# Pairs of exponential tiles added by the DMA queue in the two attentions

### Which function is being tuned?

```python
# layer 0: causal self attention plus cross attention to the context, then a feed forward
att = einsum('bhqd,bhkd->bhqk', q, k) * scale               # 1024 x 1024, causal
y = einsum('bhqk,bhkd->bhqd', softmax(where(causal, att, -inf)), v)
attc = einsum('bhqd,bhkd->bhqk', qc, kc) * scale            # 1024 x 2048
y = y + einsum('bhqk,bhkd->bhqd', softmax(attc), vc)
x = x + (y @ Wp + bp)
h = gelu(layernorm(x) @ W1[7] + b1[7])
x = x + (h @ W2[7] + b2[7]) * softmax(layernorm(x) @ Wr.T)[:, 7:8]
# layer 1: cross attention to the context, then a product in int8
x = x + (softmax(qh @ kh.T * scale) @ vh) @ Wo + bo         # 1024 x 2048
x = x + int8_product(layernorm(x), rhs)                     # rounded to +-127 per row and column
```

### What does the change do?

In cross chunks, pairs of neighbouring tiles get buffers of their own. When the values' product of the later tile is done, GpSimd issues a DMA that adds the first tile of the pair into the second, and VectorE adds the second to `acc` seven steps after its turn. The pairs are (2, 3), (7, 8), (12, 13) in each chunk of the second attention but its last, and (2, 3), (7, 8) in the first chunk of each cross unit of the first attention. In those chunks TensorE sums tile 11 alone; in the other cross chunks it sums 10, 11 and 13. The buffers used in turn go from 8 to 7 in the first attention and to 5 in the second. The conversion to float16 (`high_part`) goes from ScalarE to VectorE, the work after a chunk comes later, and `rcp` shares the buffer `den`. The loads of the last stage's first inputs go to the buffers of a segment of the attention and are issued after the last unit but one; the key and query buffers are allotted 128 partitions.

```diff
@@ -36,15 +36,16 @@
 INT8_MAX, ROUND = 127.0, 1.5 * 2.0 ** 23
-PE_SUMS = (5, 9, 13)
+PE_SUMS, PE_SUMS_LAST = (11,), (10, 11, 13)
+PAIR_LATER = 7
 HALVES = [slice(0, CH // 2), slice(CH // 2, CH)]
...
-LAG_COPIED, LAG_TURNED, LAG_INVERTED, LAG_SPREAD = (1, 1), (1, 3), (2, 4), (3, 5)
-LAG_SCALED, LAG_WHOLE, LAG_HIGH, LAG_LOW = (4, 6), (5, 7), (10, 11), (11, 12)
-LAG_LOADED, LAG_LOADED_AHEAD, LAG_STORED = 2, 20, 13
+LAG_COPIED, LAG_SUMMED, LAG_TURNED, LAG_INVERTED, LAG_SPREAD = (1, 1), (0, 6), (1, 9), (2, 10), (3, 11)
+LAG_SCALED, LAG_WHOLE, LAG_HIGH, LAG_LOW = (4, 12), (5, 13), (6, 14), (7, 15)
+LAG_LOADED, LAG_LOADED_AHEAD, LAG_STORED = 2, 20, 15
 BELOW = -1e13
@@ -784,7 +785,11 @@
                     masked = seg.causal and kt >= 4 * qc
-                    adder = "pe" if m in (PE_SUMS_CAUSAL if seg.causal else PE_SUMS) and len(kts) > 4 and cut == 0 else "dve"
+                    ahead = qc + 1 < QC or w + 1 < len(units) and not units[w + 1][0].causal
+                    joined = pairs if ahead and not seg.causal else ()
+                    direct_sums = PE_SUMS_CAUSAL if seg.causal else PE_SUMS if ahead else PE_SUMS_LAST
+                    adder = "pe" if m in direct_sums and len(kts) > 4 and cut == 0 else "dve"
+                    adder = "moved" if m in [a for a, _ in joined] else "late" if m in [b for _, b in joined] else adder
                     adder = adder if m else "none"
@@ -809,12 +813,33 @@
-        pt = s.sb("pt", [P, depth, HPG, CH], F32)
+        late_at = {t + PAIR_LATER: t for t in range(S) if steps[t][5] == "late"}
+        turn = {}
+        for t in range(S + PAIR_LATER):
+            if t < S and steps[t][5] == "dve":
+                turn[t] = len(turn) + 1
+            if t in late_at:
+                turn[late_at[t]] = len(turn) + 1
+        slot, before, holder, in_ring, pair_of, pair_use, pair_uses = [], [], {}, 0, {}, {}, [0] * len(pairs)
+        for t in range(S):
+            if steps[t][5] == "moved":
+                pair_of[t] = pair_of[t + 1] = sum(pair_uses) % len(pairs)
+                pair_uses[pair_of[t]] += 1
+                pair_use[t] = pair_use[t + 1] = pair_uses[pair_of[t]]
+            if steps[t][5] in ("moved", "late"):
+                k = depth + 2 * pair_of[t] + (steps[t][5] == "late")
+            else:
+                k, in_ring = in_ring % depth, in_ring + 1
+            slot.append(k)
+            before.append(holder.get(k))
+            holder[k] = t
...
+        own = depth + 2 * len(pairs) - len(spare)
+        pt = s.sb("pt", [P, own, HPG, CH], F32)
         acc = s.sb("acc", [P, 2, HPG, CH], F32)
...
         inv = s.sb("inv", [P, CH // BLOCK], F32)
-        rcp = s.sb("rcp", [P, CH], F32)
         t_out = s.sb("t_out", [P, slots, CH], F32)
@@ -826,14 +851,15 @@
         stored = [s.sem(f"stored{k}") for k in range(slots // QC)]
+        paired = [s.sem(f"paired{k}") for k in range(len(pairs))]
...
-            return pt[:, i % depth]
+            return pt[:, slot[i]] if slot[i] < own else spare[slot[i] - own]
...
-            return added(i + (steps[i][5] == "none"))
+            return turn[i + (steps[i][5] == "none")]
@@ -881,6 +907,12 @@
+                def load_first(w):
+                    wait_alone(sp, s.sp_passed, pv_done, ends[w])
+                    for k, sem in enumerate(stored):
+                        sp.wait_ge(sem, 32 * len(range(k, stores(w - 1), len(stored))))
+                    product.load_first(sp, io, scr)
...
                 for k, seg in enumerate(segments):
@@ -888,11 +920,9 @@
                 work += [(load_at(w), load, w) for w in range(len(units)) if uses[w]]
+                if product:
+                    work.append((ends[-2] + LAG_LOADED, load_first, len(units) - 2))
                 for _, do, w in sorted(work, key=lambda x: x[0]):
-                    if product and do is store and stores(w) == HG + 1:
-                        for k, sem in enumerate(stored):
-                            sp.wait_ge(sem, 32 * len(range(k, HG, len(stored))))
-                        product.load_first(sp, io, scr)
                     do(w)
@@ -950,7 +980,7 @@
                     if cols.start == 0:
-                        pe.wait_ge(add_done, 2 * added(chunks[c][3] - 1))
+                        pe.wait_ge(add_done, 2 * max(turn[t] for t in range(chunks[c][2], chunks[c][3]) if t in turn))
                         if opened(c):
@@ -968,7 +998,7 @@
-                at, rest = schedule([(first_part, lag(0, 0)), (second_part, lag(0, HALF_LATER))])
+                at, rest = schedule([(first_part, lag(*LAG_SUMMED)), (second_part, lag(0, LAG_SUMMED[1] + HALF_LATER))])
                 for u in range(LEAD):
@@ -989,34 +1019,30 @@
-                def high_part(c):
-                    if not unit(c).final:
-                        return
-                    k = outs(c) - 1
-                    if with_self:
-                        act.wait_ge(y_full, k + 1)
-                    else:
-                        act.wait_ge(fin_done, c + 1)
-                    v = k // QC
-                    if k % QC == 0 and v >= len(stored):
-                        act.wait_ge(stored[v % len(stored)], 32 * (v // len(stored)))
-                    act.activation(yh[:, k % slots, :], t_out[:, k % slots, :], ACT.Copy).then_inc(yh_done, 1)
...
-                at, rest = schedule([(copy_output, lag(*LAG_COPIED)), (high_part, lag(*LAG_HIGH))])
+                at, rest = schedule([(copy_output, lag(*LAG_COPIED))])
                 for u in range(U):
...
                     cut = steps[i][3]
-                    if pair == 0 and i >= depth:
-                        before = i - depth
-                        act.wait_ge(pv_done, before + 1 + (HALF_LATER if steps[before][5] == "pe" else 0))
-                        if steps[before][5] != "pe":
-                            act.wait_ge(add_done, 2 * consumed(before))
+                    if pair == 0 and before[i] is not None:
+                        old = before[i]
+                        act.wait_ge(pv_done, old + 1 + (HALF_LATER if steps[old][5] == "pe" else 0))
+                        if steps[old][5] == "moved":
+                            act.wait_ge(paired[pair_of[old]], 16 * pair_use[old])
+                        elif steps[old][5] != "pe":
+                            act.wait_ge(add_done, 2 * consumed(old))
                     act.wait_ge(qk_done, u + 1)
...
                 rest()
...
+            @block.gpsimd
+            def _(pool):
+                for t in range(S):
+                    if steps[t][5] == "late":
+                        pool.wait_ge(pv_done, t + 1)
+                        pool.dma_start(out=exps(t), in_=exps(t - 1), accum_op=ALU.add).then_inc(paired[pair_of[t]], 16)
@@ -1034,16 +1060,20 @@
                             dve.tensor_copy(a[:, :, 0:cut], other[:, :, 0:cut]).then_inc(edge_done, 1)
+                    if steps[i][5] == "late":
+                        dve.wait_ge(paired[pair_of[i]], 16 * pair_use[i])
                     for pair in range(2):
...
                         dve.wait_ge(exp_done, 2 * i + pair + 1)
-                        if added(i) > 1:
-                            dve.wait_ge(add_done, 2 * (added(i) - 2) + pair + 1)
+                        if turn[i] > 1:
+                            dve.wait_ge(add_done, 2 * (turn[i] - 2) + pair + 1)
                         dve.tensor_tensor(a[:, heads, cut:CH], other[:, heads, cut:CH], p[:, heads, cut:CH], ALU.add).then_inc(add_done, 1)
...
                     dve.wait_ge(den_done, c + 1)
+                    if c:
+                        dve.wait_ge(fin_done, c)
                     dve.transpose(den[:], pden[:]).then_inc(den_read, 1)
@@ -1053,7 +1083,7 @@
                     dve.wait_ge(inv_done, c + 1)
-                    dve.transpose(rcp[:].rearrange("p (k r) -> p k r", r=BLOCK),
+                    dve.transpose(den[:].rearrange("p (k r) -> p k r", r=BLOCK),
                                   inv[:].unsqueeze(2).to_broadcast([P, CH // BLOCK, BLOCK])).then_inc(rcp_done, 1)
@@ -1061,7 +1091,7 @@
                     dst = t_out[:, (outs(c) - 1) % slots, :] if unit(c).final else y_self[:, chunks[c][1], :]
-                    dve.tensor_tensor(dst, o[:, c % 2, :], rcp[:], ALU.mult).then_inc(fin_done, 1)
+                    dve.tensor_tensor(dst, o[:, c % 2, :], den[:], ALU.mult).then_inc(fin_done, 1)
@@ -1069,6 +1099,19 @@
                         dve.tensor_tensor(t_out[:, k % slots, :], t_out[:, k % slots, :], y_self[:, chunks[c][1], :], ALU.add).then_inc(y_full, 1)
...
+                def high_part(c):
+                    if not unit(c).final:
+                        return
+                    k = outs(c) - 1
+                    if with_self:
+                        dve.wait_ge(y_full, k + 1)
+                    else:
+                        dve.wait_ge(fin_done, c + 1)
+                    v = k // QC
+                    if k % QC == 0 and v >= len(stored):
```

(36 more changed lines are left out.)

### What did one profiled run look like?

How to read it: one execution, slowest core, us unless ns; L and a number is a source line. 1 busy time by engine, 2 the same in 40 slices (tenths; PEclk the granted TensorE clock), 3 DMA queues, 4 the chain that set the end, 5 groups by cost and what they waited for, 6 DMA issues and landing times. The chain is left out here.

```text
span 2302.9 us, 51395 instructions
## 1 busy us (share of the span) xinstructions
PE 2076.9 (90%) x22252; PEld 892.5 (39%) x22252; DVE 1609.9 (70%) x1928; ACT 1415.6 (61%) x1691; POOL 225.4 (10%) x238
## 2 busy tenths in 40 slices
PE   6996999399999999999769898999669999999986
PEld 3443444134443444443334444444324334434332
DVE  4555544399999999999745333331359999999967
ACT  3222322199999999999632212121169999999935
POOL 2332222000000000000012120201000000000003
PEclk9998999699999999999979999999879999999998
DMA  5556432434044044031043101000152222243031
GB/s 164 201 193 205 146 110 92 123 76 96 14 107 107 12 98 107 27 83 48 30 137 109 55 19 55 19 19 19 56 122 62 69 58 49 48 123 70 11 119 73
DMA packets 158078, 191.89 MB, mean 83 GB/s; under 512 B 17577, under 2 KB 120241, under 8 KB 156818
## 3 DMA queue, kind: packets, MB, share of 16 engines
q1 hardware_dynamic: 157842, 188.50, 29.0%
HBM read 116.89 MB, written 71.50 MB: 82 GB/s over the span
## 5 line engine op out<-in xcount | busy, mean ns | idle before, releaser
L1015 ACT ACTIVATE att_pt<-att_sc 128x1024 f32<-128x1024 f32 (+1 forms) x1216 | 1097.8, 1043 | 30.5 <-PE att_sc L922 20.4
L1042 DVE TENSOR_TENSOR att_acc<-att_acc,att_pt 128x1024 f32<-128x1024 f32 (+3 forms) x816 | 893.7, 1155 | 16.2 <-ACT att_pt L1015 16.2
L918 PE MATMUL att_sc<-keys_ctx_q,keys_ctx_k 97*32 97x512 f16 x8192 | 548.3, 382 | 53.4 <-DMA keys_ctx_q<-M 47.7
L936 PE MATMUL att_po<-att_pt,keys_ctx_v 128*32 128x512 f32 x4096 | 529.1, 592 | 0.0
L918 PEld LDWEIGHTS att_sc<-keys_ctx_q,keys_ctx_k 97*32 97x32 f16 x8192 | 211.6, 96 | 499.6 <-issue 268.2
L936 PEld LDWEIGHTS att_po<-att_pt,keys_ctx_v 128*32 128x32 f32 x4096 | 123.5, 110 | 100.5 <-issue 0.6
L1042 DVE TENSOR_TENSOR att_acc<-att_pt 128x1024 f32<-128x1024 f32 (+1 forms) x96 | 108.9, 1175 | 74.5 <-ACT att_pt L1015 74.5
L947 PE MATMUL att_pden<-att_pt,const_ones 128*32 128x256 f32 x1600 | 125.1, 388 | 0.0
L1503 DVE TENSOR_TENSOR ffn_htl<-ffn_h,ffn_hth 128x512 f16<-128x512 f32 x64 | 48.5, 765 | 100.6 <-POOL ffn_hth L1434 100.6
L1508 DVE SCALAR_TENSOR_TENSOR ffn_tmp<-ffn_main,ffn_b 128x512 f32<-128x512 f32 x16 | 11.1, 691 | 130.1 <-PE ffn_main L163 130.1
L1370 ACT ACTIVATE ffn_h<-ffn_main,ffn_b 128x512 f32<-128x512 f32 x64 | 43.7, 687 | 91.9 <-PE ffn_main L163 84.1
(11 more groups left out here) (238 smaller groups left out, 2663.1 us busy)
## 6 DMA issues: line engine op xcount, KB each, us to landing
VC<-ctx_v SPq DMA_DIRECT2D x16, 1024.0 KB, 4.2
keys_ctx_v<-VC SPq DMA_DIRECT2D x16, 1024.0 KB, 8.1
keys_ctx_k<-KH SPq DMA_DIRECT2D x32, 384.0 KB, 9.6
KH<-ctx_kh SPq DMA_DIRECT2D x16, 512.0 KB, 3.0
KL<-ctx_kl SPq DMA_DIRECT2D x16, 512.0 KB, 4.1
keys_ctx_q<-QH SPq DMA_DIRECT2D x64, 128.0 KB, 9.7
ffn_w<-in_L_ffn_W_dram SPq DMA_DIRECT2D x8, 1024.0 KB, 5.8
keys_ctx_k<-KL SPq DMA_DIRECT2D x16, 384.0 KB, 9.3
```

The costliest lines, as they stand in the source:

```text
L918: mm = pe.matmul(sc[keys, 2 * (u % SLOTS) + h, cut:CH], seg.k[:, kt // TT, head, kt % TT * P + band * D:kt % TT * P + (band + 1) * D], seg ...
L936: mm = pe.matmul(po[part, cut:CH], seg.v[:, kt, part], exps(i)[:, h, cut:CH], start=first, stop=last, skip_group_check=True)
L1015: act.activation(exps(i)[:, 2 * pair:2 * pair + 2, cut:CH], sc[:, 2 * (u % SLOTS):2 * (u % SLOTS) + 2, cut:CH], ACT.Exp, scale=EXP_SCALE). ...
L1042: dve.tensor_tensor(a[:, heads, cut:CH], other[:, heads, cut:CH], p[:, heads, cut:CH], ALU.add).then_inc(add_done, 1)
```

### What were the times without the change?

| | |
|---|---|
| median of 3 runs | 2303.7 us (2300.29 to 2304.27) |
| profiled execution, its own time | 2304.66 us |
| span of its profile | 2302.9 us |
| TensorE (PE) busy | 2076.9 us, 90% |
| VectorE (DVE) busy | 1609.9 us, 70% |
| ScalarE (ACT) busy | 1415.6 us, 61% |
| GpSimd (POOL) busy | 225.4 us, 10% |
| exponentials, line 1015 | x1216, 1097.8 us busy |
| adds of tiles, line 1042 | x816 and x96, 893.7 and 108.9 us busy |
| sums of tiles on PE, line 947 | x1600, 125.1 us busy |
| mean granted TensorE clock | 0.959 |

### Did it help?

Run time went up by 2.9%.

The changed kernel takes 2369.34 us (median of 4 runs, 2365.08 to 2371.79) against 2303.39 us before on the same chip: a ratio of 1.0287, 95% interval 1.0271 to 1.0302, so it is 66 us slower. Its profiled execution has a span of 2363.4 us.

A forecast was written before the change was run, and what follows sets the result against it. TensorE was taken to bound both attentions, ScalarE close behind. Fifteen second-attention chunks at 0.9 us (13.5) plus eight first-attention chunks at about 0.7 (5.5) gave 19 us off: 2285 us, range 2268 to 2320.

The forecast's parts named there:

- The sum for the second attention: Second attention: TensorE relieved 1.8 us a chunk, ScalarE limits, chunk 31.2 to 30.3 us; fifteen chunks at 0.9, 13.5 us gained.
- The sum for the first attention: First attention: eight chunks gain about 0.7 us each, as ScalarE is not relieved there; 5.5 us in all.
- one add less: VectorE, per changed chunk: one add fewer (two halves of 1.15 us), one conversion of 0.64 us more; 1.7 us freed.
- The way to slower that was named, late additions: Queue additions land late during operand loads; VectorE waits 12 us, 3 reach ScalarE in some 16 units; about 2350 us; slower 0.24.
- the 13 us of seven steps: Queue additions stay off the path if landing within seven steps, some 13 us; nearest 1 MB loads took 8.4 and 12.7 us.

### Why was the prediction wrong?

The prediction was 2285 us, 19 us faster; the kernel takes 2369.3 us, 66 us slower, and lies outside the range of 2268 to 2320.

**Main cause.** In each cross unit of the first attention TensorE now stops for 7 us (8 waits, 55.6 us) ahead of its first direct sum in the second chunk, until VectorE has transposed the denominators of the chunk before. Two parts of the change meet there. The work after a chunk was placed later, and the direct sums moved from tiles 5, 9 and 13 to 10, 11 and 13, so the transposition stands behind nine adds of 2.3 us; and the pairs shifted two adds of the first chunk from its front, where VectorE then idled 5.8 us, to its last six steps, so that VectorE enters these nine adds late. Neither alone makes the long wait. With the pairs kept and the work after a chunk four steps earlier in the first attention the kernel took 2299.7 us (2300.9 before on the same chip). With the late placement kept and no pairs in the first attention the wait shrank to 0.5 us and the kernel took 2313.8 us in one run; that is 23 us above the 2290.4 us of the kernel whose first attention was put back (the conversion stayed on VectorE), so the late placement and the moved direct sums have a cost of their own, and the pairs on top of them brought the rest. With everything kept and one or two adds of the first chunk given to TensorE it took 2350.9 and 2327.8 us, and the waits fell from 55.6 to 39.0 and 14.6 us.

**Chunk by chunk.** The time of a chunk, from the start of ScalarE's copy of the output before it to that of its own, shows where each kernel gains and loses in the first attention (us, from the traces; the causal chunk is the one of 4 steps, and the one of 8 steps took 14.7 in all of them, 11.8 where it was the last):

| kernel | first cross chunk | second cross chunk | causal chunk | first to last copy |
|---|---|---|---|---|
| before | 31.9 | 31.5 | 6.7 | 643.5 |
| changed | 30.5 | 39.7 to 43.0 | 6.7 | 713.5 |
| changed, work after a chunk four steps earlier | 30.2 | 32.0 to 33.0 | 7.8 to 8.4 | 649.6 |
| changed, no pairs there, 8 buffers, sums 10, 11, 13 in every cross chunk | 32.9 | 33.0 | 6.7 | 662.6 |
| changed, one add given to TensorE | 30.9 | 35.4 to 40.6 | 6.7 | 699.0 |
| changed, two adds given to TensorE | 31.8 | 33.8 to 39.9 | 6.7 | 668.9 |
| first attention put back, conversion left on VectorE | 31.4 | 31.5 | 6.8 | 640.2 |

So the pairs did speed up the chunks that have them, by 1.4 us each, of which 0.5 are there too with the conversion moved and the rest put back. The chunks behind them, in which the prediction had nothing to count, lost 8 to 11 us each. With the transposition earlier the second cross chunks and the short causal chunks still lost what the first ones gained, which is why the pairs earn nothing there.

**What is beyond the waits.** The stretch with the first attention in it grew by 69.3 us, 13.7 more than the waits. Behind a wait the matmuls run slower for a while. The windows view of the changed kernel, around one wait (columns: PE, weight loads, DVE, ACT, POOL busy, granted clock, DMA share, GB/s):

```profile
580.00:600.00 20.00, 19.76 (x272) 6.71 (x268) 20.00 (x20) 19.81 (x23) 0.00 (x0) 1.00 0.54 112
600.00:607.50 7.50, 0.67 (x16) 0.10 (x4) 7.50 (x8) 2.34 (x3) 0.00 (x0) 0.72 0.00 0
607.50:615.00 7.50, 7.45 (x92) 2.96 (x96) 6.00 (x7) 3.88 (x4) 0.00 (x0) 0.82 0.01 2
615.00:630.00 15.00, 14.62 (x288) 6.67 (x284) 11.28 (x17) 12.36 (x17) 0.00 (x0) 1.00 0.01 3
```

The granted clock is full, 2.4 GHz, before; in the stretch in which TensorE stands still it has fallen (0.72 in the mean), it is 0.82 in the next 7.5 us of work, so part of that ran at 1.2 GHz, and it is full again after. The Trainium skill, TensorE: Matmul & The Clock Gate, in the section on the HAM clock gate, has it that the throttled state is the default and that activity releases it; the trace agrees: an idle engine lost its clock (0.72) and regained it under work (1.00). The clock fell so around all eight waits of the changed kernel; its mean over the first two of these chunks is 0.91 and 0.92. The kernel with two adds given to TensorE shows what that costs. Two of its second cross chunks, one with a wait of 4.5 us and one with a wait of 1.4:

```profile
750.20:790.10 39.90, 35.45 (x508) 13.69 (x504) 34.63 (x34) 30.07 (x34) 0.00 (x0) 0.91 0.24 51
...
843.30:877.20 33.90, 32.55 (x508) 13.33 (x504) 31.93 (x32) 30.05 (x33) 0.00 (x0) 1.00 0.27 56
```

The clock fell in the one and not in the other. The wait was 3.1 us longer and the chunk 6.0 us, so some 3 us went with the clock (an estimate from these two chunks; no run kept the wait and the clock apart). While TensorE lay still in the changed kernel the DMA engines were idle too (share 0.00), so it was not transfers that it waited for.

**The sum for the second attention: mechanism right, but the last chunk left out.** The prediction said that TensorE, relieved of two sums a chunk, would hand the limit to ScalarE, and that a chunk would fall from 31.2 to 30.3 us. From 1860 to 2160 us the changed kernel ran 316 exponentials, the full-size ones of `att_pt` and of the lent buffer together:

```profile
L1034 ACT ACTIVATE att_pt<-att_sc 128x1024 f32<-128x1024 f32 x296 | 276.4, 1092 | 1.2
...
L1034 ACT ACTIVATE keys_q<-att_sc 128x1024 f32<-128x1024 f32 x20 | 19.6, 1050 | 0.0
```

That is 300 / 316 x 32 = 30.4 us a chunk, 0.8 us less; 15 chunks would give 12 us. The stage became only 5.9 us shorter. The rest went in its last chunk, which the prediction took as unchanged. It has no pairs, and direct sums at 10, 11 and 13 like the second chunks of the first attention; TensorE waits 4.0 us for the transposition there as well. Its time, between the last two copies of an output, was 29.2 us and is 36.1 us. Before, then in the changed kernel:

```profile
2166.09 0.60 ACT L990 ACTIVATE att_o<-att_po 128x512 f32<-128x512 f32 x1 [0.62 <-PE att_po L936]
2195.26 0.60 ACT L990 ACTIVATE att_o<-att_po 128x512 f32<-128x512 f32 x1 [2.25 <-PE att_po L936]
```

```profile
2221.07 0.60 ACT L1020 ACTIVATE att_o<-att_po 128x512 f32<-128x512 f32 x1 [0.19 <-PE att_po L966]
2257.14 0.60 ACT L1020 ACTIVATE att_o<-att_po 128x512 f32<-128x512 f32 x1 [2.36 <-PE att_po L966]
```

By itself this part of the change is still a gain: with the first attention put back the kernel took 2290.4 us, 10 us less than before, and its trace has the second attention 6.9 us shorter.

**The sum for the first attention: the step that failed.** The prediction gave it 5.5 us of gain from TensorE's relief in eight first chunks, and put the eight second chunks at nothing. The first chunks gained even more than it said, 1.4 us for 0.7 (it held that ScalarE is not relieved there, but 16 of the 32 conversions taken from ScalarE lie in this attention). The second chunks lost 8 to 11 us each, most of it in the 55.6 us of waits. The prediction counted VectorE's work by the chunk ("one add less"). In the first chunk of the first attention there is not even one add less: 15 tiles less two pairs and one direct sum are 12 adds, as before. And a total says nothing on when work is due: the prediction did not follow `pden` from the transposition, moved from step 3 to step 9, to the direct sum at step 10 that needs it free, nor noticed that in the second chunk the sums which relieve VectorE had moved from 5, 9, 13 to the end. VectorE is busy 294.53 of 340 us there, less than before (318.78); it was never short of time on average.

**The way to slower that was named, late additions, was not the main cause.** The prediction named additions by the queue that land after the seven steps they have, and put them at 48 us. They landed within 6.9 to 17.0 us, median 10.2, against the 13 us of seven steps. VectorE waited for them 3.7 us in the first attention:

```profile
DVE att_acc L1070 <- DMA att_pt<-att_pt: 3.7, 4, 1.7
```

and 22.4 us in the second, which was faster all the same. A late one can add to the waits of TensorE: in the kernel with two adds given to TensorE one landed 3.0 us late, and the wait behind it was 4.5 us where the others were 1.3 to 1.7. ScalarE's list of waits in the changed kernel's first attention has none for a buffer, so the ring of 7 did not bind. The Trainium skill, DMA: Bandwidth & Descriptors, in the section on the anatomy of one DMA, fits 2.0 us plus the bytes over 436 GB/s for a transfer issued by GpSimd, which makes an estimate of 4.4 us for 1 MB; the additions here took 10.2 us in the median and 6.9 at the least, more than that fit.

**What stays open.** How much of the carried delay comes from the two late adds and how much from the other work moved to later steps wasn't tried apart; the run without pairs keeps the later steps and shows that they alone leave the wait at 0.5 us. That run is a single one. What makes it 23 us slower than the kernel with the first attention put back is placed but not explained in full: its 15 intervals of cross chunks are 1.5 us longer each. The wait of 0.5 us is a part of it, and TensorE's weight loads waited for exponentials 318 times, 124.8 us in all, against 190 times and 69.2 us with the sums back at 5, 9 and 13, so bunching the direct sums late in the chunk may be the other; the place of the sums was not tried apart from the place of the work after a chunk. Why the short causal chunks take 1.1 to 1.6 us longer with the work after a chunk four steps earlier was not pursued: TensorE's waits for the last add of a chunk, 13 of 1 us, are part of it.

### What carries over to other kernels?

When an engine is freed or loaded, write down its work step by step between the points where another engine needs something from it; here VectorE's total fell (294.53 of 340 us for 318.78) while one deadline was missed by 7 us, eight times. Do it for the chunks that the change leaves alone too, as they share the engines' order with those that it touches: here it was they that lost. Deferring work (a late add, a later epilogue) makes idle time early and a backlog at the end, and the next consumer of a shared accumulator pays for it. Check each shared buffer, here the one tile `pden` for the sums of two chunks, for the distance in steps between its reader and its next writer, and give that distance the reader's worst backlog.

### What did the runs show of the hardware?

An accumulating transfer of 1 MB within SBUF does not slow VectorE's adds: a tile's two adds took 2.35 us in the changed kernel's first attention and 2.35 us before, and in the second one, where additions ran most of the time, one add took 1215 ns in the mean against 1213. The DMA engines spend more on it: in the changed kernel from 1860 to 2160 us the packets of the additions, 30.82 MB, took 50.6% of the 16 engines' time, and those of ordinary loads and stores, 19.68 MB, 27.1%; per MB that is 1.64 against 1.38 percent, though the two also differ in the size of their packets.

```profile
q0 software_dynamic: 4227, 30.82, 50.6%
q1 hardware_dynamic: 17859, 19.68, 27.1%
```

The float16 conversion of 128x512 takes 419 ns on VectorE (median) where ScalarE took 644 ns (mean, kernel before).
